# Slot attention's update: candidate plus z times the excess, with a softmax sum moved ahead of it

## The diff under test

The four VectorE instructions that made the new slots as (1 - z) n + z h become three that make n + z (h - n). The first three of the old four did not all need the candidate `cand`; the new ones all do, the first directly. The sum and reciprocal of the first softmax part (`softmax_sum(u, 0)`) are moved ahead of them.

```diff
-    new_share = sb("new_share", [P, HS])
-    old_twice = sb("old_twice", [P, HS])
+    excess = sb("excess", [P, HS])
...
                 dve.tensor_tensor(cand_in[:, :], cand_in[:, :], xn_bank, ALU.add).then_inc(cand_in_ready, 1)
-                dve.wait_ge(tanh_z_ready, u)
-                dve.tensor_scalar(new_share[:, :], tanh_z[:, :], -0.5, 0.5, ALU.mult, ALU.add)
-                dve.scalar_tensor_tensor(old_twice[:, :], tanh_z[:, :], 1.0, sl, ALU.add, ALU.mult).then_inc(share_ready, 1)
-                dve.wait_ge(share_ready, u)
-                dve.wait_ge(cand_ready, u)
-                dve.tensor_tensor(new_share[:, :], new_share[:, :], cand[:, :], ALU.mult).then_inc(new_ready, 1)
-                dve.wait_ge(new_ready, u)
-                dve.scalar_tensor_tensor(sl, old_twice[:, :], 0.5, new_share[:, :], ALU.mult, ALU.add).then_inc(slots_ready, 1)
             if inside(u, UN):
                 softmax_sum(u, 0)
+            if inside(u - 1, UN):
+                dve.wait_ge(cand_ready, u)
+                dve.tensor_tensor(excess[:, :], sl, cand[:, :], ALU.subtract).then_inc(share_ready, 1)
+                dve.wait_ge(share_ready, u)
+                dve.wait_ge(tanh_z_ready, u)
+                dve.scalar_tensor_tensor(excess[:, :], tanh_z[:, :], 1.0, excess[:, :], ALU.add, ALU.mult).then_inc(new_ready, 1)
+                dve.wait_ge(new_ready, u)
+                dve.scalar_tensor_tensor(sl, excess[:, :], 0.5, cand[:, :], ALU.mult, ALU.add).then_inc(slots_ready, 1)
+            if inside(u, UN):
                 softmax_share(u, 0)
```

## The program it belongs to

```python
def gru_cell(x, h, wih, whh, bih, bhh):
    ...
    r = jax.nn.sigmoid(xr + hr)
    z = jax.nn.sigmoid(xz + hz)
    n = jnp.tanh(xn + r * hn)
    return (1.0 - z) * n + z * h
...
for _ in range(NUM_ITERS):                       # 3
    sn = rmsnorm(slots, slot_norm_w)
    q_proj = sn @ Wq.T
    scores = jnp.einsum('bkd,bmd->bkm', q_proj, k_proj) * SCALE
    attn = jax.nn.softmax(scores, axis=-2)
    attn = attn / (jnp.sum(attn, axis=-1, keepdims=True) + EPS)
    updates = jnp.einsum('bkm,bmd->bkd', attn, v_proj)
    slots = gru_cell(updates, slots, gru_wih, gru_whh, gru_bih, gru_bhh)
return slots
```

## Baseline

| what | value |
|---|---|
| time, median of 3 runs | 2745.64 us (2745.2 to 2746.27) |
| the profiled execution | 2747.22 us, span of its instructions 2745.4 us |
| granted TensorE clock, mean of the span | 0.939 |
| slot rounds, first query matmul to last slot update | 1908.7 to 2463.3 us of the span |
| busy, share of the span | PE 89%, PEld 69%, DVE 59%, ACT 41%, POOL 26% |
| L1818 (share of the candidate), mean of one, 2100 to 2200 us | 285 ns |
| L1819 (share of the old slots), the same | 417 ns |
| L1717 (squares on ScalarE), the same | 416 ns |
| L1791 (softmax sum), L1793 (its reciprocal), the same | 540 ns, 224 ns |

### Its profile

How to read it: one execution, slowest core, us unless ns; L and a number is a source line. 1 busy time by engine, 2 the same in 40 slices (tenths; PEclk the granted TensorE clock), 3 DMA queues, 4 the chain that set the end, 5 groups by cost and what they waited for, 6 DMA issues and landing times. The chain is left out here.

```text
span 2745.4 us, 80415 instructions
## 1 busy us (share of the span) xinstructions
PE 2448.5 (89%) x32396; PEld 1896.3 (69%) x32396; DVE 1613.4 (59%) x4013; ACT 1116.2 (41%) x2893; POOL 723.8 (26%) x1567
## 2 busy tenths in 40 slices
PE   6999999989998999999999999795677777778988
PEld 4888888863446999999999999242445555554644
DVE  2777777757885444444444443283676676665954
ACT  2787877861001222222222222303444344434565
POOL 1777777730000000000000000003444444403620
PEclk7999999999999999999999999797898898877999
DMA  2111111125000000000000001004333333200000
GB/s 78 34 32 31 32 32 31 32 73 156 1 1 11 9 9 9 9 14 9 9 13 11 9 9 37 10 1 117 95 97 93 95 95 95 73 1 8 3 9 31
DMA packets 74026, 104.04 MB, mean 38 GB/s; under 512 B 5384, under 2 KB 62992, under 8 KB 72720
## 3 DMA queue, kind: packets, MB, share of 16 engines
q1 hardware_dynamic: 73744, 99.80, 12.6%
HBM read 91.00 MB, written 8.65 MB: 36 GB/s over the span
## 5 line engine op out<-in xcount | busy, mean ns | idle before, releaser
L982 ACT COPY a_v_sb<-banks 128x512 f32<-128x512 f32 x256 | 168.9, 660 | 546.7 <-PE banks L909 546.7
L998 DVE SCALAR_TENSOR_TENSOR a_q_sb<-banks,a_ks_sb 128x512 f32<-128x512 f32 x256 | 177.0, 691 | 267.0 <-PE banks L909 267.0
L909 PE MATMUL banks<-a_xnc_sb,xT_sb 128*64 128x128 f32 x4096 | 269.6, 274 | 7.4 <-DMA a_xnc_sb<-a_xn 6.8
L909 PE MATMUL banks<-a_xnc_sb,a_wv_sb 128*64 128x128 f32 x4096 | 268.6, 273 | 0.0
L1088 POOL COPY e_share_sb<-e_weight_sb 128x32 f32<-128x32 f32 (+1 forms) x8 | 1.6, 209 | 989.0 <-SPq L1043 921.8
L952 PE MATMUL banks<-a_out_sb,a_wo_sb 64*128 64x128 f32 x4096 | 261.2, 278 | 0.9 <-DVE a_xc_sb L1019 0.9
L952 PEld LDWEIGHTS banks<-a_out_sb,a_wo_sb 64*128 64x128 f32 x4096 | 238.1, 188 | 9.2 <-DVE a_out_sb L1008 1.0
L909 PEld LDWEIGHTS banks<-a_xnc_sb,xT_sb 128*64 128x64 f32 x4096 | 233.2, 137 | 10.0 <-issue 8.3
L909 PEld LDWEIGHTS banks<-a_xnc_sb,a_wv_sb 128*64 128x64 f32 x4096 | 233.9, 137 | 0.0
L786 PE MATMUL banks<-a_xn_sb,a_wk_sb 128*64 128x512 f32 x1024 | 221.7, 596 | 2.4 <-PEq L97 2.4
L803 DVE SCALAR_TENSOR_TENSOR a_acc_sb<-banks,a_acc_sb 128x512 f32<-128x512 f32 x248 | 171.4, 691 | 41.6 <-PE banks L786 41.6
(11 more groups left out here) (292 smaller groups left out, 4977.1 us busy)
## 6 DMA issues: line engine op xcount, KB each, us to landing
s_keysT_sb<-ctxT SPq DMA_DIRECT2D x32, 516.0 KB
s_row_rstd_sb<-s_key_rows SPq DMA_DIRECT2D x32, 516.0 KB, 9.9
x_raw_sb<-ctx SPq DMA_DIRECT2D x128, 128.0 KB, 2.1
s_raw_sb<-ctx SPq DMA_DIRECT2D x32, 510.0 KB
a_wo_sb<-a_wo SPq DMA_DIRECT2D x2, 2048.0 KB, 31.7
xT_sb<-xT SPq DMA_DIRECT2D x1, 2048.0 KB, 7.9
a_wk_sb<-a_wk SPq DMA_DIRECT2D x1, 2048.0 KB, 9.3
a_x<-xT_sb SPq DMA_DIRECT2D x1, 2048.0 KB, 13.9
```

Source lines behind the costliest of these rows:

```text
L909: last = pe.matmul(bank[r * LD:(r + 1) * LD, i * LN:(i + 1) * LN], w[:, h * LD:(h + 1) * LD], xnc[k][:, r, :], start=True, stop=True)
L982: act.copy(v[:, :, g * HB:(g + 1) * HB], v_bank[g % 2][:, :].rearrange("p (h n) -> p n h", n=LN)).then_inc(v_kept, 1)
L998: dve.scalar_tensor_tensor(q[:, :, g * HB:(g + 1) * HB], q_bank[g % 2][:, :].rearrange("p (h n) -> p n h", n=LN), 0.0, sums, ALU.max, ALU. ...
```

## Expected

The prediction took a unit's cycle to be bound by the path from candidate through slots, squares and matmul to the mean: 41 units x 0.42 = 17 us, so 2745.6 + 17 = 2763 us, range 2755 to 2769.

## Measured

The kernel now needs 0.70% more time.

| what | before | with the change |
|---|---|---|
| time, median | 2746.27 us (7 runs, 2741.95 to 2752.22) | 2763.52 us (7 runs, 2758.93 to 2779.1) |
| ratio to before, 95% interval | 1 | 1.0070 (1.0051 to 1.0089) |
| the profiled execution, and its span | 2747.22 us, 2745.4 us | 2763.31 us, 2761.3 us |
| VectorE instructions, busy | 4,013, 1613.4 us | 3,965, 1606.3 us |
| one unit at its shortest, TensorE's granted clock 1.00 | 9.32 us | 9.69 us |

A forecast was written before the change was run, and what follows sets the result against it.

The forecast's parts named there:

- VectorE is nearly always busy: Slot rounds: VectorE was taken as nearly always busy except while waiting for the mixing matmuls; a unit's cycle runs through its list.
- two paths tie at the mean: Mean of the squares: the squares' matmul and VectorE's earlier work end within about 0.04 to 0.07 us before the change.
- 0.4 us of VectorE work: VectorE's list ahead of the mean: the change removes about 0.4 us of work a unit.
- The sum fits into the wait for the candidate: Ahead of the candidate: sum and reciprocal (0.80 us) fill the gap the two shares (0.70) filled.
- The unit gets 0.42 us longer: Slot rounds: the later slots delay the mean; less about 0.04 us of slack, a unit is longer by about 0.42 us.
- the delay of the slots: Behind the candidate: three dependent instructions follow instead of two, so the slots come 0.46 us or a little more later.
- Some seven units absorb the delay, 41 do not: Of 48 units, some seven at chunk changes wait for the next keys and absorb the delay; 41 lengthen, 17 us.
- The time, 2763 us: Whole kernel: 2745.6 + 17 = 2763 us, range 2755 to 2769; chance of slower 0.88.
- VectorE waits at the mean, the second softmax sum behind it: At the mean after the change: VectorE arrives early and waits, with the second softmax sum behind it; no size given.
- The strongest counter-case, 2728 us,: The mean arrives well ahead; VectorE's list is the cycle, up to 0.42 us a unit shorter; unlikely, chance of faster 0.06.

## Looking back

### Why the prediction was right, and what in it was off

**The main cause.** Before, two VectorE instructions in a row followed the candidate, and two others ran while ScalarE computed it. The new form has three in a row behind the candidate. The slots come 0.39 us later after it (0.95 against 0.56 us), the mean of their squares with them, and the unit, whose cycle runs through that mean, went from 9.32 to 9.69 us. With the three new instructions alone, the sum left in its old place, the kernel took 2765.7 us against 2748.1 before; with the sum moved and the middle one of the three left out, so that two stand in a row, a unit fell to 9.23 us and the time to 2751.4 us. That is the cause shown: the three instructions in a row that the new formula puts behind the candidate, not the moved sum.

**VectorE is nearly always busy, and two paths tie at the mean.** The tie was there. The prediction read from the rows that the matmul over the squares ended 0.07 us before the mean started and that VectorE's own list brought it there at the same moment. That list began, in the same unit of the kernel before, with

```profile
2162.58 0.42 DVE L1816 TENSOR_TENSOR s_cand_in_sb<-s_cand_in_sb,banks 128x256 f32<-128x256 f32 x1
```

and took 3.31 us from there to the mean at 2165.89. With the change it was 3.66 us (2169.38 to 2173.04), of which 0.73 us are the new wait, so the list itself took 2.93 us. It became 0.38 us shorter, the slots came 0.39 us later, and VectorE waits 0.73 us: some 0.04 us of slack had been there. After the change VectorE waits at the mean in all 48 units, 41.8 us in sum, against 2 waits before. "Nearly always busy" was too strong: in two units at a granted clock of 0.99 VectorE worked for 15.39 of 18.65 us, and it sat idle before the product with the candidate too, 0.23 us. So most of the "0.4 us of VectorE work" removed was that idle time, now filled; VectorE's busy time fell by 0.15 us a unit. Taking one instruction from ahead of the candidate out of the old kernel left its time at 2747.1 against 2748.1 us and its unit at 9.32 us.

**The sum fits into the wait for the candidate.** Right: the first new instruction started 0.03 us after the candidate ended. Because it fitted, the move cost no time; it brought no more than 0.03 us a unit.

**The unit gets 0.42 us longer.** The direction and the mechanism were right, the size 0.05 us too big: 0.37 us measured. The term sized wrongly was the delay of the slots. It was taken as one whole start-to-start time of 0.46 us or a little more, with the first new instruction starting where the old product did or 0.1 us later. But the old product had started 0.10 us after the candidate's end and the new first instruction starts after 0.03, so 0.39 us came of it.

**Some seven units absorb the delay, 41 do not.** About right as a count: of the 47 intervals from one unit's inversion of the norm to the next, 40 have no wait for keys, 7 have one. That the 7 absorb it can't be read off, since they sum to 134.3 us after and 128.7 before, and to 130.9 to 133.8 us in kernels whose unit was no longer than before. 40 x 0.37 is 15 us, where 17 were forecast.

**The time, 2763 us.** Measured 2763.5, 17 us over before. That the sum came out so near is partly luck: the longer unit explains 15 us, and the ratio's interval alone runs from 14 to 24 us. The other terms between the two profiled executions were in no term of the prediction: 6.0 us more in units above their shortest, at a lower granted clock, 5.6 us more in the intervals with a wait for keys, and 10.8 us less outside the slot rounds. Which of them make up the 2 us between 15 and 17, the runs don't settle.

**VectorE waits at the mean, the second softmax sum behind it.** True, and it was the later of the ways by which the delay passed on, but only by 0.13 us. When the mean was moved behind the second softmax sum, the second share came 0.8 us sooner after the mean, and a unit fell only from 9.69 to 9.56 us. The other way, through TensorE's first mixing and next scores, which also stand behind the mean, was not in the prediction and holds the rest.

**The strongest counter-case, 2728 us,** needed the mean to be ready well ahead of its place. The 0.73 us of idle time before it with the change shows that it was not.

The Trainium skill, "VectorE: DVE Perf Modes", section "Rules for kernel authors", advises for chained operations to minimize the number of instructions and not the semaphores. By that rule the change would have been faster: one instruction less in each of 48 units. The runs show otherwise here. The number fell from 4,013 to 3,965 and the time rose by 17 us, because what counted was how many instructions stood in a row behind ScalarE's result.

### What to carry to other kernels

When an expression is rewritten, count the instructions behind the operand that comes last, not the instructions. (1 - z) n + z h has two there when n comes last; n + z (h - n) has three, and here it was the dearer form though it is the shorter one. Before crediting a removed instruction, look at what ends the idle time near it: if its engine waits for another right behind, the time only becomes idle time. Work moved into a wait brings nothing while the next wait of that engine hangs on the same chain.

### What the runs showed of the hardware

**An instruction that waits for the one just ahead of it started 0.12 us later.** VectorE instructions of 128x256 f32, 0.42 us long, were followed after 0.46 us when the next one waited on a semaphore for them (2170.96 to 2171.42 with the change), and after 0.34 us when the next one's semaphore had long been set (2171.42 to 2171.76). It is so in every unit: 0.458 to 0.461 us and 0.341 to 0.344 us. The Trainium skill, "VectorE: DVE Perf Modes", section "The DRAIN you can't avoid", says of eight tensor_copy instructions that a semaphore after each costs nothing extra. Here each instruction signals one, and that alone does not tell the two cases apart; the wait for the instruction just ahead does, and by measurement it costs 0.12 us.

**Two equal instructions, 0.55 and 1.22 us.** Units of the first, second and seventh of the eight chunks are longer in every kernel in which VectorE's mean stands ahead of the second softmax sum: 9.98 us before and 10.36 us after, against 9.32 and 9.69 elsewhere, at a granted clock of 1.00 in either. GpSimd's and VectorE's timeline of before show where, first in such a chunk:

```profile
1953.72 0.82 POOL L1351 TENSOR_TENSOR s_keys_sb<-s_raw_sb,s_key_rstd_sb 86x384 f32<-86x384 f32 x1
1953.74 1.22 DVE L1798 TENSOR_TENSOR s_attn_sb<-s_less_sb,s_rtotal_sb 86x384 f32<-86x384 f32 x1
```

and then in a middle one:

```profile
2080.26 0.56 DVE L1798 TENSOR_TENSOR s_attn_sb<-s_less_sb,s_rtotal_sb 86x384 f32<-86x384 f32 x1
...
2080.32 1.18 POOL L1351 TENSOR_TENSOR s_keys_sb<-s_raw_sb,s_key_rstd_sb 86x384 f32<-86x384 f32 x1
```

Whichever starts first runs at its own pace, and the other is longer: a few hundredths of a us decide over 0.66 us of a unit. In the trace of before, GpSimd's instruction is just ahead (by 0.02 us) in 12 such pairs, and the share then takes 1.22 us each time; the share is just ahead (by 0.06 us) in 17, and takes 0.55 us each time. The Trainium skill, "SBUF — State Buffer", section "SBUF: two separate sides", describes such a lock between VectorE with two SBUF inputs and GpSimd, which goes to the one that starts first; these rows agree on which one is held up. What it cost the one held up was 0.66 us for the share (1.22 against 0.56) and 0.36 us for GpSimd's instruction (1.18 against 0.82). When the mean was moved behind the second sum, the share no longer met GpSimd's instruction in this way: none of the 96 shares took over 0.88 us, and those units took 9.56 us like the others, 0.80 us less than with the change.

**That gain did not reach the time.** With the mean behind the second sum, the 40 intervals without a wait for keys (from one of GpSimd's 48 inversions of the norm to the next, one a unit) would sum to 382.4 us at their shortest, as before the change (382.7), but they summed to 423.1 us, as with the change (424.1). Lines of such stretches follow: start and end, length, the busy time and number of instructions of PE, PEld, DVE, ACT and POOL, then TensorE's granted clock, and the DMA's share and GB/s. A clock of 1.00 is 2.4 GHz; in a stretch with less, part ran at 1.2 GHz. Before, one unit each:

```profile
2098.30:2110.30 12.00, 10.43 (x94) 7.88 (x98) 7.73 (x21) 4.63 (x11) 5.52 (x8) 0.73 0.01 2
2110.30:2119.60 9.30, 7.65 (x90) 5.13 (x90) 7.72 (x21) 4.63 (x11) 5.44 (x7) 1.00 0.01 2
```

With the mean behind the second sum, in the same chunk:

```profile
2094.30:2106.00 11.70, 9.76 (x94) 7.14 (x95) 7.26 (x20) 4.69 (x11) 3.83 (x6) 0.79 0.23 64
2106.00:2117.40 11.40, 9.48 (x90) 7.07 (x91) 7.36 (x20) 4.63 (x11) 5.27 (x7) 0.80 0.01 2
2117.40:2129.50 12.10, 10.12 (x92) 7.52 (x93) 7.46 (x20) 4.63 (x11) 5.29 (x7) 0.76 0.01 1
```

The units shown in which the clock is low for a part take 11.4 to 12.1 us and not 9.3 to 9.7. Of the 40 intervals those at a granted clock below 0.97 hold nearly all that goes beyond the shortest: 16 intervals with 19.9 of 20.4 us before, 20 with 26.3 of 26.5 us with the change, and 22 with 40.5 of 40.7 us when the mean also stood behind the second sum. Between its first and last inversion of the norm that kernel had a granted clock of 0.84, against 0.87 before and 0.85 with the change, and over the whole span 0.933 to 0.934 in all four runs, where the kernel before had 0.938 to 0.942. Why the clock was lower with this order, no run here shows. What the shorter units gave was lost again in the units at a lower clock; that a change of the clock alone did it was not tested.
